# Token layers behind attention: an order written item by item, biases as products, and one layer in 32-bit products

### Which function is being tuned?

```
x = layernorm(x + attention(x))      # 16 heads of 64, causal softmax, @ Wo + bo
x = layernorm(x + ffn(x))            # relu(x @ q(W1).T + b1) @ q(W2).T + b2, 512 wide;
                                     # q(W) = clip(round(W / (mean|W| + 1e-5)), -1, 1)
x = layernorm(x + attention1(x))     # quantised attention; its result is proj_b unless
                                     # a check on the inputs fails
x = layernorm(x + experts(x))        # softmax gate, one of 16 experts a token, 128 tokens
                                     # an expert at most, two layers each, times the gate
```

### What does the change do?

The steps of every item are written out (`PE_AT` to `ONCE_AT`), as are their order within a step. The ten low halves of VectorE go to GpSimd. From step 322 on, the fills take turns over all eight banks. The biases bo, b1 and b2 are split into three bf16 rows once and are added in the open bank by a product with ones, three rows deep and 512 columns wide, ahead of the others. The normalised rows come from ScalarE (`scale`) or, for the second normalisation, from GpSimd (`second`); the third normalisation takes `r` times one over the deviation plus `proj_b` directly, since a shift of all values of a row drops out in it. The first turn transposes 32-bit rows. Groups 0 and 1 split afterwards, from the bank (`turn_low`, `up` on VectorE); groups 2 and 3 (`WIDE`) go through `up` and `down` in 32 bits without halves, with widened weights. The row of `span` is one 32-bit product too. In `one_over_deviation` four operations ahead of the Newton steps become two. Wo and the FFN's weights load at unit 280.

```
-GROUP_AT = (294, 300, 309, 324)
+LATE = 2
+PE_STAGES = (("project", 0), ("project", 1), ("project", 2), ("turn", 0), ("up", 0), ("up", 1), ("up", 2), ("up", 3),
+             ("down", 0), ("turn3", 0), ("gate", 0), ("count", 0), ("turn", 1), ("span", 0))
+ACT_STAGES = (("norm", 0), ("turn", 0), ("up", 0), ("up", 1), ("up", 2), ("up", 3), ("third", 0), ("turn3", 0), ("turn", 1))
+DVE_STAGES = (("norm", 0), ("turn_low", 0), ("up", 0), ("up", 1), ("up", 2), ("up", 3), ("norm", 1),
+              ("gate", 0), ("count", 0), ("span", 0))
+POOL_STAGES = (("second", 0), ("scatter", 0))
+PE_AT = ((291, 293, 294, 299, 300, 301, 301, 301, 303, 308, 309, 310, 344, 345), (303, 304, 305, 309, 312, 314, 315, 315, 316, 324, 326, 329, 345, 345), (317, 319, 319, 324, 326, 326, 327, 327, 330, 335, 337, 338, 344, 344), (321, 322, 324, 328, 330, 330, 331, 331, 333, 338, 340, 340, 350, 358))
+ACT_AT = ((297, 300, 301, 301, 302, 302, 306, 309, 342), (309, 310, 315, 315, 316, 316, 322, 327, 349), (323, 325, 327, 328, 329, 329, 333, 336, 343), (327, 328, 329, 331, 331, 332, 340, 340, 352))
+DVE_AT = ((293, 300, 300, 301, 301, 302, 304, 309, 310, 346), (304, 310, 314, 315, 316, 317, 319, 328, 331, 347), (321, 327, 321, 322, 327, 331, 332, 340, 340, 348), (326, 335, 324, 329, 330, 337, 337, 341, 342, 356))
+POOL_AT = ((331, 325), (336, 336), (341, 344), (359, 347))
+ONCE_AT = (282, 288, 291, 296, 298, 300, 319, 336, 338, 337, 354, 353, 318, 368)
+WIDE = (2, 3)
...
+    once = (("dve", "sums"), ("dve", "wo"), ("pe", "sums"), ("dve", "quantise"), ("pe", "turn_w"), ("act", "place_w"),
+            ("dve", "qkv"), ("pe", "turn_qkv"), ("act", "place_qkv"), ("dve", "spread"), ("pe", "b1"), ("act", "b1"),
+            ("act", "widen"))
...
+            if i < NU + LATE:
+                bank = 9 - (before if kept is None else kept)
+            else:
+                bank = (before + 1) % 8
...
+    c.step(dve.scalar_tensor_tensor(half, variance, 0.5, half_eps, ALU.mult, ALU.add))
+    c.step(dve.scalar_tensor_tensor(s.bitcast(I32), half.bitcast(I32), 0.5, bits, ALU.mult, ALU.add))
...
-    return dve.tensor_scalar(out, x[:, k, :], t.mv[:, k, 0:1], t.rstd[:, k:k + 1], ALU.subtract, ALU.mult)
+    return dve.scalar_tensor_tensor(out, x[:, k, :], t.rstd[:, n, 4 * g + k:4 * g + k + 1],
+                                    t.off[:, n, 4 * g + k:4 * g + k + 1].broadcast_to([P, D]), ALU.mult, ALU.add)
...
-    def on_pool(u):
-        return u.index < REST or u.index % 3 > 0
...
+                out, c = bank(fill), slice(f * P, (f + 1) * P)
+                pe.matmul(out, t.bias3[:, c], t.onesb[0:3, :].unsqueeze(1).broadcast_to([3, 4, P]), start=True, stop=False)
+                if g in WIDE:
+                    pe.wait_ge(t.widened, 2)
+                    last = pe.matmul(out, t.w1w[:, c], t.x1w[g % 2][:], start=False, stop=True)
...
+            def scale(g, n):
+                act.wait_ge(t.off_ready, OFFS.index((g, n)) + 1)
+                for k in range(4):
+                    j = 4 * g + k
+                    x = t.x3[g][:, k, 0:D] if n else t.x1[g][:, k, :]
+                    last = act.activation(x, x if n else t.r[g][:, k, :], ACT.Identity, scale=t.rstd[:, n, j:j + 1],
+                                          bias=t.off[:, n, j:j + 1])
...
+            def up(g, f):
+                fill = FILLS["up", g, f]
+                hi, lo = t.up_hi[g][:, f, :], t.up_lo[g][:, f, :]
+                dve.wait_ge(t.up_high, FT * g + f + 1)
+                dve.scalar_tensor_tensor(lo, bank(fill), 0.0, hi, ALU.max, ALU.subtract).then_inc(t.tail_free[fill.bank], 1)
...
+                    last = dve.scalar_tensor_tensor(x[:, k, :], t.r[g][:, k, :], t.rstd[:, 1, 4 * g + k:4 * g + k + 1],
+                                                    t.pb_b[:], ALU.mult, ALU.add)
...
+            def second(g):
+                pool.wait_ge(t.mean_ready, g + 1)
+                for k in range(4):
+                    last = pool.tensor_scalar(t.x[:, 4 * g + k, :], t.r[g][:, k, :], t.mv[:, 1, 4 * g + k, 0:1],
+                                              t.rstd[:, 1, 4 * g + k:4 * g + k + 1], ALU.subtract, ALU.mult)
+                last.then_inc(t.x2_ready, 1)
...
+            def load_weights():
+                scored(HEADS - 3)
+                sp.dma_start(m.wo[:], ins["L0_attn_Wo"].rearrange("(a p) n -> p a n", p=P)).then_inc(t.late_w, 16)
+                sp.dma_start(m.ffn_w1[:], ins["L0_ffn_W1"].rearrange("(a p) n -> p a n", p=P)).then_inc(t.late_w, 16)
+                sp.dma_start(m.ffn_w2[:], ins["L0_ffn_W2"]).then_inc(t.late_w, 16)
...
+                if i == 70:
+                    send_bias()
+                if i == 280:
+                    load_weights()
                 if i == 281:
                     load_x()
```

More of the change, by code:

```diff
@@ L247, in put @@
     def put(engine, i, what, g=0, part=0):
         steps[engine].setdefault(i, []).append((what, g, part))
-    for g in range(GROUPS):
[L251 to L293, removed]
+    put("dve", 60, "bias")
+    put("dve", 100, "bias_sent")
+    once = (("dve", "sums"), ("dve", "wo"), ("pe", "sums"), ("dve", "quantise"), ("pe", "turn_w"), ("act", "place_w"),
+            ("dve", "qkv"), ("pe", "turn_qkv"), ("act", "place_qkv"), ("dve", "spread"), ("pe", "b1"), ("act", "b1"),
+            ("act", "widen"))
@@ new lines, in tail_steps @@
+    for (engine, what), i in zip(once, ONCE_AT):
+        put(engine, i, what)
+    for g in range(GROUPS):
+        for (what, part), i in zip(PE_STAGES, PE_AT[g]):
+            put("pe", i, what, g, part)
+        for (what, part), i in zip(ACT_STAGES, ACT_AT[g]):
+            put("act", i, what, g, part)
+        for (what, part), i in zip(DVE_STAGES, DVE_AT[g]):
+            if what not in ("turn_low", "up") or g not in WIDE:
+                put("dve", i, what, g, part)
+        for (what, part), i in zip(POOL_STAGES, POOL_AT[g]):
+            put("pool", i, what, g, part)
@@ L294, in tail_steps @@
     for engine in ("pe", "act", "dve"):
-        put(engine, end, "check")
+        put(engine, ONCE_AT[-1], "check")
     return steps
 def tail_fills():
-    fills, made, before, kept = {}, [0, 0], 1, None
+    fills, made, before, kept = {}, [0] * 8, 5, None
     for i in sorted(TAIL["pe"]):
@@ L316 @@
 TAIL = tail_steps()
+OFFS = [(g, 2 * part) for i in sorted(TAIL["dve"]) for what, g, part in TAIL["dve"][i] if what == "norm"]
 FILLS = tail_fills()
@@ L820, in project @@
                 fill = FILLS["project", g, 0]
+                out = bank(fill)
                 if part == 0:
@@ L856, in down @@
+                last.then_inc(t.tail_full[fill.bank], 1)
             def down(g):
-                pe.wait_ge(t.up_lo_done, (g + 1) * FT)
                 fill = start("down", g)
-                for k in range(4):
-                    out, tok = bank(fill)[:, k * P:(k + 1) * P], slice(k * P, (k + 1) * P)
-                    for f in range(FT):
-                        pe.matmul(out, t.up_hi[g][:, f, tok], t.w2t[:, f, :], start=(f == 0), stop=False)
-                        last = pe.matmul(out, t.up_lo[g][:, f, tok], t.w2t[:, f, :], start=False, stop=(f == FT - 1))
+                out = bank(fill)
@@ L1063, in tail @@
                 for what, g, part in TAIL["act"].get(i, ()):
-                    if what == "place":
+                    if what == "turn":
                         place(g, part)
@@ L1287, in bounds @@
+                statistics(dve, c, t, x, 2, g, t.off_ready)
             def bounds(g):
@@ L1367, in tail @@
                         bounds(g)
-                    elif what == "slots":
+                    elif what == "count":
                         fill = wait_full(dve, "count", g)
@@ L1469, in _ @@
             for i in range(STEPS):
-                if i < NU and on_pool(UNITS[i]):
-                    low(UNITS[i])
+                if i < NU:
+                    make_low(UNITS[i])
                 for what, g, part in TAIL["pool"].get(i, ()):
-                    if what == "bias":
-                        bias(g)
-                    elif what == "up":
-                        low_up(g, part)
+                    if what == "second":
+                        second(g)
                     else:
-                        send_tile(g, part)
+                        send(g)
```

368 lines of the change are left out of this document (189 added, 179 removed).

### What did one profiled run look like?

One profiled execution on the slowest core, in us unless ns is written; L12 is line 12 of the kernel. 1 busy time (PEld: TensorE's weight loads), 2 busy tenths in 40 slices (PEclk: granted clock), 3 DMA queues, 4 the chain that ended last, 5 costly groups with the idle time before them and its releaser, 6 DMA issues. The chain is left out here.

```text
span 976.9 us, 26051 instructions
## 1 busy us (share of the span) xinstructions
PE 797.9 (82%) x10837; PEld 523.2 (54%) x10837; DVE 639.5 (65%) x1421; ACT 639.6 (65%) x847; POOL 635.8 (65%) x393
## 2 busy tenths in 40 slices
PE   5789999999999999999999999998865858632570
PEld 2344555666566666656566666665643645521570
DVE  5687778666776766767666676758839672646016
ACT  4347768788888887887888878887554526020342
POOL 6246777879888888888888888888443336131150
PEclk9789999999999999999999999999977765665695
DMA  6122138231231213023220412323100000430342
GB/s 172 39 45 45 28 83 183 50 73 24 50 81 37 45 33 85 17 58 74 46 45 19 93 24 45 73 60 67 18 1 1 12 12 7 132 106 8 98 148 83
DMA packets 91855, 56.72 MB, mean 58 GB/s; under 512 B 40394, under 2 KB 88136, under 8 KB 91606
## 3 DMA queue, kind: packets, MB, share of 16 engines
q1 hardware_dynamic: 89990, 52.00, 22.7%
q0 software_dynamic: 1024, 1.45, 0.5%
q10 hardware_dynamic: 720, 1.57, 0.4%
HBM read 16.64 MB, written 5.26 MB: 22 GB/s over the span
## 5 line engine op out<-in xcount | busy, mean ns | idle before, releaser
L1444 POOL TENSOR_TENSOR prob_lo<-prob,prob_hi 128x896 f16<-128x896 f32 (+2 forms) x310 | 565.5, 1843 | 186.4 <-ACT prob L1023 157.7
L1136 DVE TENSOR_REDUCE part_max<-psum 128x2 f32<-128x1024 f32 (+1 forms) x320 | 333.3, 1059 | 86.5 <-PE psum L729 66.6
L1020 ACT ACTIVATE prob_hi<-psum 128x1024 f16<-128x1024 f32 (+1 forms) x320 | 288.6, 902 | 143.4 <-PE psum L777 139.2
L1023 ACT ACTIVATE prob<-psum 128x1024 f32<-128x1024 f32 (+1 forms) x320 | 288.2, 900 | 0.0
L774 PE MATMUL psum<-high 128*128 128x512 f16 (+3 forms) x640 | 230.1, 360 | 47.8 <-ACT prob L1023 19.5
L800 PE MATMUL psum<-v,prob_hi 128*128 128x65 f16 x2176 | 238.6, 196 | 0.7 <-issue 0.7
L802 PE MATMUL psum<-v,prob_hi 128*128 128x64 f16 x2176 | 236.8, 194 | 0.5 <-issue 0.5
L804 PE MATMUL psum<-v,prob_lo 128*128 128x65 f16 x2176 | 236.8, 196 | 0.0
L777 PE MATMUL psum<-mixed 65*128 65x512 f16 (+3 forms) x640 | 226.4, 358 | 0.0
L800 PEld LDWEIGHTS psum<-v,prob_hi 128*128 128x128 f16 x2176 | 203.1, 99 | 37.5 <-issue 18.6
L802 PEld LDWEIGHTS psum<-v,prob_hi 128*128 128x128 f16 x2176 | 204.2, 99 | 15.1 <-issue 2.0
(11 more groups left out here) (210 smaller groups left out, 960.7 us busy)
## 6 DMA issues: line engine op xcount, KB each, us to landing
high<-kq SPq DMA_DIRECT2D x128, 128.0 KB
mixed<-kq SPq DMA_DIRECT2D x64, 128.0 KB
ew<-in_L_ffn_W SPq DMA_DIRECT2D x32, 256.0 KB
expert_rows<-zero SPq DMA_DIRECT2D x1, 1032.0 KB, 10.0
xe<-expert_rows SPq DMA_DIRECT2D x4, 258.0 KB, 4.2
prob<-in_L_attn_x SPq DMA_DIRECT2D x4, 256.0 KB, 6.3
mixed<-shift SPq DMA_DIRECT2D x64, 1.0 KB
expert_out<-zero SPq DMA_DIRECT2D x1, 1024.0 KB, 12.0
```

The costliest lines, as they stand in the source:

```text
L1020: act.activation(m.prob_hi[i % HI_RING][:, 0:u.width], src, ACT.Exp, scale=EXP_SCALE)
L1023: act.activation(m.prob[i % PROB_RING][:, 0:u.width], src, ACT.Exp, scale=EXP_SCALE)\
L1136: last = dve.tensor_reduce(m.part_max[:, g % 2, :, r, c:c + 1], src[:, :, col:col + width], AX, ALU.max)
L1444: pool.tensor_tensor(m.prob_lo[i % LOW_RING][:, c], m.prob[i % PROB_RING][:, c], m.prob_hi[i % HI_RING][:, c], ALU.subtract).then_inc(low_ ...
```

### How fast was the old version?

| | us |
|---|---|
| median of three executions | 976.37 (975.16 to 976.71) |
| the profiled execution | 978.94 |
| its span, first to last instruction | 976.9 |
| TensorE busy in it | 797.9 (82%) |
| VectorE, ScalarE, GpSimd busy | 639.5, 639.6, 635.8 (65% each) |
| mean granted TensorE clock | 0.902 |

### Did it help?

Faster: a run takes 5.4% less time than it did.

The changed kernel takes 924.05 us (median of 4 runs, 919.92 to 926.61) against 976.54 us (975.16 to 977.35) of the kernel before beside it: ratio 0.946, 95% interval 0.942 to 0.950. The forecast was 926 us. The profiled execution took 922.53 us with a span of 920.8.

The account below looks back on a forecast made before the run. Order, not work, was taken to bound the stretch of attention's last units. 691.0 + 95 + 79 + 62.2 = 927 us of span; plus 2.0 minus 2.6 gives 926 us, forecast range 905 to 950 (outer range 888 to 966).

Parts of the forecast that it names:

- The first stretch: From TensorE's sums at 691.0 us to the last `invert`: 95 us forecast, against 150.7 before.
- The floor of 71: TensorE's summed work from the sums to the last `invert`, at full clock: 71 us.
- the stalls: Waits left ahead of the last `invert`, four kinds: 24 us together, 9 to 55 by their spread.
- the wait for `quantise`: At step 298 `turn_w` waits for `quantise`, which VectorE begins only behind the first normalisation: 4 us.
- the round of place, low, up, low in two groups: Transpose, place, low, up, ReLU, low, down leaves TensorE about 5 us short of work in each of two groups: 10.
- the port: VectorE's small operations held by GpSimd's low halves: six chains, one hold of 1.6 each, half on the path: 5 us.
- the clock: TensorE's clock falls in some of the gaps ahead of the last `invert`: 5 us.
- The port rival: Seven waits of one low half add 15 us to each of six chains: +90 us, median near 1015; chance 0.10, shared with another misplaced wait.
- The second stretch: From the last `invert` to the experts, the check ending last: 79 us (68 to 92), against 71.9 before.
- the 32-bit products: Up and down products of groups 2 and 3: 8.2 us a group with biases, against 4.6 in f16 halves.
- Behind that: From the experts to the end, four closing normalisations lose two small operations each: 62.2 us of 63.3.
- The moved loads: `wo`, `ffn_w1`, `ffn_w2` load behind unit 279, hidden behind TensorE's bound stretch: nothing, at most 3 us.

Follow-up runs that it names:

- e1: Changed kernel with all new operations, but the first layer's items back at the fixed distances of the kernel before: 992.54 us, ratio 1.013 to 1.020 to the kernel before.
- e10: Changed kernel with the bias products made with 128 rows, 125 of them zero, instead of 3 rows: 919.99 us.
- e12: e9's order, with GpSimd making only 8 columns of each low half from unit 290 on, the rest left out of the result: 909.94 us.
- e5: Changed kernel with two ScalarE scalings of group 0 moved later, x1 from step 297 to 299 and x3 from 306 to 308: 926.33 us.
- e6: Changed kernel with GpSimd writing low halves from unit 290 on as prob times zero, one input instead of two, leaving them out of the result: 917.58 us.
- e9: Changed kernel with e5's two moves, and the weights quantised on VectorE at step 292 instead of 296: 925.78 us.
- e8: Changed kernel with the check of the quantised attention moved ahead on GpSimd, TensorE and VectorE, into idle time: 913.50 us.
- e3: Changed kernel with groups 2 and 3 in f16 halves too, no 32-bit products, their low halves made on VectorE: 935.72 us.
- e11: Changed kernel with the steps of e8 and e9 together, only places changed: 915.52 us.
- e4: Changed kernel with one step moved: GpSimd makes group 3's second normalised tensor ahead of the scatters of groups 2 and 3: 925.47 us.
- e7: Changed kernel with each of the 24 bias products of the layers made three times, result the same: 942.12 us.

### Why was the prediction right, and where not?

**The first stretch: 95 forecast, 88.8.** That it hangs on order is shown (e1: 157.4 with the same operations at the old distances). The floor of 71 and the stalls can be set against rows. The three-row bias products cost more than I took: with f16 products the step of a bias and two products is 0.85 us (three biases of group 0 at 718 to 719) and 0.65 in e10, so 0.20 us more each; with the same for projections and down products (an estimate), the 13 of the sum give 2.6. Then e12 closes: 71 + 2.6 + waits of 4.1 + nothing for a clock of 1.00 = 77.7, the measured value. In the kernel after, the clock stood at 0.50 twice in the stretch (length, busy TensorE, clock, DMA):

```profile
709.89:713.31 3.42, 3.12 (x22) 0.50 0.00 0
740.61:747.44 6.83, 5.78 (x42) 0.50 0.14 27
```

Half of the busy time in them is 4.4, and 71 + 2.6 + waits 10.7 + clock 4.4 = 88.7. That both close so well is in part luck: in e10 TensorE is busy 76.7 us in this stretch instead of 78.1, at the same clock, which puts the 2.6 nearer 1.4.

So the term was mis-sized by its stalls: 24 forecast, 17.8 measured above the floor (88.8 less 71), of which 2.6 is the dearer bias products. Of its four kinds,
- the wait for `quantise`, 4 us: TensorE waits 4.1 at the place named, but for `prob`; the wait for `quantise` stands hidden behind it and is 6.4 once `prob` is out of the way (e5). The size was hit by luck;
- the round of place, low, up, low in two groups, 10 us: 1.5 (`x1t`, `up_lo`). This part failed: TensorE is hardly short of work there. The wait of 3.8 us at 738, for `prob` behind the scaling of x3, I had not listed;
- the port, 5 us: e6 gives 5.2 back with shorter holds, and e12, without GpSimd's work and in e9's order, 11.4 (89.1 to 77.7). Both include the clock that comes back with the waits, so the port and the clock do not add up as two terms;
- the clock, 5 us: 4.4.

The port rival priced seven holds of 2.13 a chain; there are none to two (four at most in e9). What spoke against it, that a stalled TensorE starves GpSimd, is what e9 shows from the other side. The rule of the Trainium skill (SBUF — State Buffer, section "Who interferes with whom"), that the rewritten two-input operations still meet GpSimd's reads, holds here beside the two-input low halves: 2.13 us for `off` at 730.98. It does not hold beside every operation of GpSimd that reads SBUF, as the last section shows, and there the measurement decides.

**The second stretch: 79 forecast, 79.1.** Its chain was right, and that the check ends last (e8). The exact hit is luck, since sizes were off and cancelled: a 32-bit up product with its bias is 1.38 us at full clock, where I took 1.11, but only two of eight ran at half clock (2.54 and 2.39 a step), so both groups took 22.1 us (790.5 to 812.6) instead of 24; they began 2 us later than I had them; four scalings on GpSimd take 3.1 us, not 2.1. Two of group 2's four up products ran at half clock in the kernel after; in e6 and e9 three and in e12 four did, `r` of group 3 came 1.5, 1.8 and 3.4 us later behind the last `invert`, and the stretch is 81.6, 81.6 and 83.3. So part of what e12 won ahead came back here.

One step failed in kind: I let the 32-bit products cost TensorE 3.6 us a group and give nothing on the path. They cost 3.8 a group (9.7 against 5.9), and in e3's order their absence costs 12 us, by what VectorE then has to do there.

**Behind that** 62.2 forecast, 62.4. The moved loads show no cost: the sums start at 690.5, before at 690.8.

### What carries over to other kernels?

Where queues run in order and no engine is full, price the places before the operations: the same operations gave -5.4% in one order and +1.7% in another. Before a wait is taken away, look at which engines then run side by side: here TensorE's wait kept GpSimd's low halves away from VectorE's chain, and taking the wait away by order (e5, e9, e11) gained nothing. The last thing to end is found with one step moved, and what to move next is read from its own stretch, not from a median in which a clock that falls or not makes 3 us (e4).

### What did the runs show of the hardware that I had not expected?

- A bf16 product of 3 rows and 512 columns between products of 128 rows costs 0.42 to 0.52 us, with 128 rows 0.22 (e10 and the rows of the kernel after). It is the change of the row count that costs: three such products in a row start 0.22 us apart in e7 (716.50, 716.72, 716.94), and the product of 128 rows behind them 0.31 later (717.25).
- TensorE's granted clock stayed at 0.50 for 18 us of work without a gap in e7, and for some 7 us (788 to 795) in the kernel after. With 128 rows those 7 us stay (e10), so the row count does not make them; what does, and what keeps it low in e7, is open.
- GpSimd's operation with one input held `off` for 1.05 us and let it end 1.7 us ahead of its own end (728.65 against 730.37); with two inputs both end together (733.11 and 733.10 in the kernel after). Its scaling by two values a partition (3.16 us from 808.35) ran beside a VectorE chain in which the longest small operation took 0.26 us.
